# Attention output moved to feature-major tiles by transfers, expert choice taken quad by quad, shared products spread between scatters

### What is the reference?

```python
qkv = (x @ w_qkv).reshape(B, L, 3, H, HD)
q, k, v = rope(q), rope(k), v                     # per head
att = softmax(einsum('bhqd,bhkd->bhqk', q, k) * scale)
out = einsum('bhqk,bhkd->bhqd', att, v).reshape(B, L, D)
x = layernorm(x + out @ w_proj)
scores = sigmoid(x @ gate_w)
_, selected = top_k(scores + expert_bias, 2)
top = take_along_axis(scores, selected, 1); top = top / (top.sum(-1) + 1e-20)
shared = silu(x @ shared_gate_w) * (x @ shared_up_w) @ shared_down_w
routed = sum over e of comb[:, e] * (silu(g_e) * u_e @ experts_down[e])
x = layernorm(x + shared + routed)
```

### Which lines change?

The value tiles hold ones in their upper 16 columns instead of a single one and zeros, so that the accumulator has the sum in 16 partitions. SyncE's transfers gather output and sums into feature-major tiles, VectorE inverts the sums for two units at a time, and GpSimd multiplies. V is projected two tiles per bank. The norm stage reads the feature-major output directly, without a sorting copy, transposes or a loop; it chooses the experts four quads behind the norm, and loads the constants of the mixture. GpSimd runs two shared products before the scatters and the other six between them; the counting matmuls come first on TensorE.

```diff
-V_AT = [7, 10, 11, 12]
+V_AT = [7, 11]
...
-def turned_at(t):
-
-    return t > KT and t % KT == 1
+def divided_at(t):
+
+    return t > KT and t % KT == KT // 2 and (t // KT - 1) // 2 % 2 == 1
...
+            def place_out(half):
+                u, h = half // 2, half % 2
+                b, c = u // GROUPS, u // 2 % 2
+                cols = slice(h * HALF, (h + 1) * HALF)
+                sp.wait_ge(acc_copied, half + 1)
+                if u >= 4:
+                    sp.wait_ge(normalised, (u // 2 - 2) * 2 + h + 1)
+                for j in range(HG):
+                    to = (u % 2 * HG + j) * HD
+                    sp.dma_start(attn_t[to:to + HD, b, c, cols], acc_sb[h][j * VW:j * VW + HD, :]).then_inc(moved[h], 16)
+                    sp.dma_start(sums[c][to:to + HD, cols], acc_sb[h][j * VW + HD:(j + 1) * VW, :]).then_inc(moved[h], 16)
...
                 if u + 1 < UNITS:
                     load_k_stack(u + 1)
+                if u > 0:
+                    place_out(2 * u - 1)
...
+                place_out(2 * u)
                 if u + 1 < UNITS:
                     place_negmax(u + 1, 0)
+            place_out(2 * UNITS - 1)
...
-            def turn_out(half):
-                n = at["out", half]
-                pe.wait_ge(group_freed, n - (GROUP_RING - 1))
-                pe.wait_ge(acc_copied, half + 1)
-                for q in range(4):
-                    last = nc.tensor.transpose(maxima_ps[n % GROUP_RING][:, q * P:(q + 1) * P], acc_sb[:, q * P:(q + 1) * P], eye_f[:, :])
-                last.then_inc(group_filled, 1)
...
-            def normalise(half):
-                n = at["out", half]
-                dve.wait_ge(group_filled, n + 1)
-                out4 = maxima_ps[n % GROUP_RING][:, 0:HALF].rearrange("p (t g c) -> p t g c", g=HG, c=VW)
-                nc.vector.reciprocal(recip[half % 2][:, :, :], out4[:, :, :, HD]).then_inc(recip_done, 1)
-                dve.wait_ge(recip_done, half + 1)
-                dst = attn[:, half * (4 * HG * HD):(half + 1) * (4 * HG * HD)]
-                nc.vector.tensor_tensor(dst.rearrange("p (t g d) -> p t g d", g=HG, d=HD), out4[:, :, :, 0:HD],
-                                        recip[half % 2][:, :, :].unsqueeze(3).broadcast_to([P, 4, HG, HD]), ALU.mult).then_inc(group_freed, 1)
+            def invert(half):
+                u, h = half // 2, half % 2
+                cols = slice(h * HALF, (h + 1) * HALF)
+                dve.wait_ge(moved[h], (u + 1) * MOVED)
+                nc.vector.reciprocal(sums[u // 2 % 2][:, cols], sums[u // 2 % 2][:, cols]).then_inc(inverted, 1)
...
-                if turned_at(t):
-                    normalise(t // KT - 1)
+                if divided_at(t):
+                    invert(t // KT - 1)
...
+            def normalise(pair):
+                b, c = pair // 2, pair % 2
+                for h in range(2):
+                    cols = slice(h * HALF, (h + 1) * HALF)
+                    pool.wait_ge(inverted, pair * 2 + h + 1)
+                    nc.gpsimd.tensor_tensor(attn_t[:, b, c, cols], attn_t[:, b, c, cols], sums[c][:, cols], ALU.mult)\
+                        .then_inc(normalised, 1)
...
                     load_q_stack(u + 1)
+                if u >= 2 and u % 2 == 0:
+                    normalise(u // 2 - 1)
...
+            def choose(g):
...
+                then(nc.vector.tensor_tensor(biased[:, :, :], scores3, per_tile(bias_sb[:, :]), ALU.add))
+                for k in range(2):
+                    then(nc.vector.tensor_reduce(best[:, :], biased[:, :, :], AX.X, ALU.max))
+                    then(nc.vector.tensor_tensor(marks[:, :, :], biased[:, :, :], wide(best[:, :]), ALU.is_equal))
+                    then(nc.vector.tensor_tensor(marks[:, :, :], marks[:, :, :], per_tile(falling[:, :]), ALU.mult))
+                    then(nc.vector.tensor_reduce(best[:, :], marks[:, :, :], AX.X, ALU.max))
+                    then(nc.vector.tensor_tensor(choice.chosen[:, k, of_quad, :], per_tile(falling[:, :]), wide(best[:, :]), ALU.is_equal))
+                    if k == 0:
+                        then(nc.vector.scalar_tensor_tensor(biased[:, :, :], choice.chosen[:, 0, of_quad, :], -3.0e38, biased[:, :, :],
+                                                            ALU.mult, ALU.add))
+                nc.vector.tensor_tensor(choice.both_b[:, of_quad, :], choice.chosen[:, 0, of_quad, :], choice.chosen[:, 1, of_quad, :],
+                                        ALU.add).then_inc(chosen_done, 1)
+
+            for g in range(QUADS + 4):
+                if g < QUADS:
+                    normalise(g)
+                if g >= 4:
+                    choose(g - 4)
...
-            for q in range(QUADS):
+            for q in range(2):
                 multiply(q)
             pool.wait_ge(slots_set, 1)
...
                 for t in range(TILES):
+                    if k == 0 and t % 4 == 0 and 2 <= t // 4 + 1 < QUADS:
+                        multiply(t // 4 + 1)
                     nc.gpsimd.indirect_dma_start(rows_dram, bass.IndirectOffsetOnAxis(slots[:, k * TILES + t:k * TILES + t + 1], 0),
                                                  x1[:, t, :], None).then_inc(scattered[k], 16)
...
+            count()
             for q in range(QUADS + 1):
...
-                if q == 2:
-                    count()
```

More of the change, by code:

```diff
@@ L73, in extras_of @@
             found.append(("qk", 1, k))
-        if 1 <= k <= KT:
+        if 1 <= k <= KT // 2:
             found.append(("v", 0, k - 1))
@@ L156, in attention @@
         negmax_t = sb("negmax_t", [M_ROWS * HG * 4, P])
-        acc_sb = sb("acc_sb", [P, HALF])
-        recip = [sb(f"recip{p}", [P, 4, HG]) for p in range(2)]
+        acc_sb = [sb(f"acc_sb{p}", [P, HALF]) for p in range(2)]
+        sums = [sb(f"sums{c}", [P, L]) for c in range(2)]
         ids = sb("ids", [P, ROUTED_TILES], U32)
@@ L194, in attention @@
         acc_copied = sem("acc_copied")
-        recip_done = sem("recip_done")
+        moved = [sem(f"moved{h}") for h in range(2)]
+        inverted = sem("inverted")
+        normalised = sem("normalised")
         block = ctx.enter_context(nc.Block())
@@ L201, in attention @@
         PLACED = 2 * M_ROWS * 16
+        MOVED = 2 * HG * 16
+        attn_t = attn[:, :].rearrange("p (b c t) -> p b c t", b=B, c=2)
         @block.sync
@@ L302, in values @@
                     if t == 0:
-                        pe.wait_ge(v_cleared, 4)
+                        pe.wait_ge(v_cleared, 2)
                     if kt == 0 and t > 0:
@@ L324, in project_v @@
                 out = bank(at["v", b, tile])
-                for k in range(2):
-                    last = nc.tensor.matmul(out[:, 0:D], xt_sb[:, k, tile * P:(tile + 1) * P],
-                                            w_sb[:, k, :, 2 * HG * HD:3 * HG * HD], start=(k == 0), stop=(k == 1))
+                for n in range(2):
+                    for k in range(2):
+                        last = nc.tensor.matmul(out[:, n * D:(n + 1) * D], xt_sb[:, k, (2 * tile + n) * P:(2 * tile + n + 1) * P],
+                                                w_sb[:, k, :, 2 * HG * HD:3 * HG * HD], start=(k == 0), stop=(k == 1))
                 last.then_inc(bank_filled, 1)
@@ L409, in copy_acc @@
                 act.wait_ge(pv_done, (half + 1) * KT)
-                if half > 0:
-                    act.wait_ge(group_filled, at["out", half - 1] + 1)
-                nc.scalar.copy(acc_sb[:, :], acc_ps[:, :]).then_inc(acc_copied, 1)
+                if half >= 2:
+                    act.wait_ge(moved[half % 2], half // 2 * MOVED)
+                nc.scalar.copy(acc_sb[half % 2][:, :], acc_ps[:, :]).then_inc(acc_copied, 1)
             for c in range(2):
@@ L484, in _ @@
                 first_rope(h)
-            for t in range(-LEAD, ALL_STEPS + 2):
+            for t in range(-LEAD, ALL_STEPS + KT):
                 r = t + LEAD
@@ L535, in _ @@
             for p in range(2):
-                nc.gpsimd.memset(v_sb[p][:, :, :, :], 0.0).then_inc(v_cleared, 1)
+                nc.gpsimd.memset(v_sb[p][:, :, :, HD:VW], 1.0).then_inc(v_cleared, 1)
             load_q_stack(0)
-            pool.wait_ge(v_cleared, 2)
-            for p in range(2):
-                nc.gpsimd.memset(v_sb[p][:, :, :, HD:HD + 1], 1.0).then_inc(v_cleared, 1)
             for p in range(2):
@@ L554, in _ @@
                 clear_rows(u)
+            normalise(UNITS // 2 - 1)
             for p in range(2):
@@ L571, in in_turn, with attention_norm_router @@
         emit(j, j % slots, lambda l, j=j: j - l < n)
-def attention_norm_router(nc, x, w_proj, gate_w, eye, attn, x1, x1_t, router, load_shared, load_gate_up, load_down):
+def attention_norm_router(nc, x, w_proj, gate_w, eye, attn, x1, x1_t, router, choice, bias, before, iota_dram, result_ids,
+                          load_shared, load_gate_up, load_down):
     with ExitStack() as ctx:
@@ L584, in sem @@
             return ctx.enter_context(nc.semaphore(name))
```

(203 more changed lines are left out.)

56 lines of the change are left out of this document (12 added, 44 removed).

### What did one profiled run look like?

How to read it: one execution, slowest core, us unless ns; L and a number is a source line. 1 busy time by engine, 2 the same in 40 slices (tenths; PEclk the granted TensorE clock), 3 DMA queues, 4 the chain that set the end, 5 groups by cost and what they waited for, 6 DMA issues and landing times. The chain is left out here.

```text
span 1258.1 us, 21693 instructions
## 1 busy us (share of the span) xinstructions
PE 1039.5 (83%) x7794; PEld 511.5 (41%) x7795; DVE 850.0 (68%) x1173; ACT 725.6 (58%) x1435; POOL 489.0 (39%) x592
## 2 busy tenths in 40 slices
PE   1999999999999999999999999979892008999600
PEld 0433334443334343334343333348751007777500
DVE  3669888889888889887888899417382004445355
ACT  0148777778777778777777788833241002333235
POOL 5523342433532523533433440003126764555544
PEclk7669999999999999999999999989797558999955
DMA  5222331231430331430321331028102224444266
GB/s 145 42 35 61 94 61 50 70 60 37 113 65 31 69 74 39 102 82 31 69 64 49 65 80 42 2 62 280 29 4 71 96 101 139 151 138 149 93 197 203
DMA packets 66203, 105.21 MB, mean 84 GB/s; under 512 B 11840, under 2 KB 48064, under 8 KB 66112
## 3 DMA queue, kind: packets, MB, share of 16 engines
q1 hardware_dynamic: 50752, 61.94, 18.6%
q0 software_dynamic: 15360, 42.04, 11.8%
HBM read 36.76 MB, written 33.63 MB: 56 GB/s over the span
## 5 line engine op out<-in xcount | busy, mean ns | idle before, releaser
L454 DVE TENSOR_REDUCE negmax<-maxima_ps 128x1 f32<-128x1024 f32 x512 | 624.9, 1224 | 122.7 <-PE maxima_ps L290 119.4
L405 ACT ACTIVATE probs<-scores_ps 128x512 f32<-128x512 f32 x1024 | 557.2, 597 | 100.6 <-PE scores_ps L275 57.7
L290 PE MATMUL maxima_ps<-k_st,q_st 48*128 48x512 f32 x1024 | 374.5, 455 | 22.3 <-DMA k_st<-part 18.6
L275 PE MATMUL scores_ps<-q_st,k_st 50*128 50x512 f32 x1024 | 376.6, 447 | 0.0
L308 PE MATMUL acc_ps<-probs,v_sb 128*32 128x256 f32 x4096 | 328.7, 393 | 9.0 <-ACT acc_sb L412 8.6
L275 PEld LDWEIGHTS scores_ps<-q_st,k_st 50*128 50x128 f32 x1024 | 156.5, 186 | 203.3 <-ACT probs L405 158.8
L523 POOL DMA_DIRECT2D q_st<-part x192 | 96.0, 508 | 237.7 <-PE scores_ps L275 224.7
L290 PEld LDWEIGHTS maxima_ps<-k_st,q_st 48*128 48x128 f32 x1024 | 153.9, 189 | 33.9 <-issue 22.0
L308 PEld LDWEIGHTS acc_ps<-probs,v_sb 128*32 128x32 f32 x4096 | 81.7, 108 | 195.7 <-issue 115.6
L1059 ACT ACTIVATE gate<-bank 128x128 f32<-128x128 f32 x80 | 22.2, 277 | 150.1 <-PE bank L1002 150.1
L993 PE MATMUL bank<-idn,rows 128*128 128x128 f32 x160 | 31.4, 279 | 87.7 <-DMA rows<-rows_dram 87.4
(11 more groups left out here) (125 smaller groups left out, 947.7 us busy)
## 6 DMA issues: line engine op xcount, KB each, us to landing
q_st<-part POOLq DMA_DIRECT2D x192, 64.0 KB, 4.5
rows_dram<-blank POOLq DMA_DIRECT2D x16, 642.5 KB, 3.6
rows<-rows_dram SPq DMA_DIRECT2D x20, 514.0 KB, 3.8
k_st<-part SPq DMA_DIRECT2D x64, 128.0 KB, 5.1
routed<-out_dram SPq DMA_DIRECT2D x16, 512.0 KB, 6.1
swapped<-raw SPq DMA_DIRECT2D x60, 128.0 KB, 2.0
xt_sb<-in_x_t SPq DMA_DIRECT2D x4, 1024.0 KB, 5.0
k_st<-part SPq DMA_DIRECT2D x64, 64.0 KB, 5.2
```

Of the source, the lines that this page charges most:

```text
L275: nc.tensor.matmul(out[:, :], k_st[w % 2][base:base + ROWS + M_ROWS, n % 2, s % KT * P:(s % KT + 1) * P].bitcast(F32R), q_st[w % 2][base:b ...
L290: mm = nc.tensor.matmul(maxima_ps[n % GROUP_RING][:, kh * HALF:(kh + 1) * HALF], q_st[w % 2][base:base + ROWS, qt // 4, j % 2, qt % 4 * P: ...
L405: nc.scalar.activation(probs[t % PROBS][:, n, :], scores_ps[at["score", t, n] % RING][:, :], ACT.Exp, scale=SCALE).then_inc(bank_freed, 1)
L454: nc.vector.tensor_reduce(negmax[m // KT][:, group_head(m, i), m // 2 % 4:m // 2 % 4 + 1], maxima_ps[n % GROUP_RING][:, :], AX.X, ALU.max, ...
```

### What were the times without the change?

| | us |
|---|---|
| median of 3 runs | 1260.28 |
| profiled execution, its span | 1259.91, 1258.1 |
| TensorE busy | 1039.5 (83%) |
| VectorE busy | 850.0 (68%) |
| ScalarE busy | 725.6 (58%) |
| GpSimd busy | 489.0 (39%) |
| attention, to the last scaling of its output | 0 to 832.3 |
| norm and router: first sum, last row tile written | 845.7, 898.6 |
| choice of experts on VectorE, slots written | 913.2 to 923.8, 934.1 |
| scatters issued by GpSimd | 951.5 to 1035.1 |
| first routed tile | 1040.8 |

### What happened to the run time?

Change in run time: +4.6%.

The changed kernel takes 1317.83 us, the median of 4 runs (1314.41 to 1323.71), against 1259.7 us before, now the median of 4 runs: a ratio of 1.0465, 95% interval 1.0426 to 1.0505. Slower was forecast, but 58 us slower lies above the range of 1245 to 1285 us.

The account below looks back on a forecast made before the run. The prediction took TensorE and VectorE together to bound attention, so that holding VectorE holds TensorE. Terms of +7, +10, -3 and -4 us on the 1259.7 us before gave its 1269 us, range 1245 to 1285.

Parts of the forecast that it names:

- the end of attention: At attention's end, eight transfers, a reciprocal and a GpSimd product replace 1.5 us of transposes and scaling: +10 us.
- stall TensorE for all 3.3 us: In attention, half of the fourteen reciprocals among maxima stand in plain steps and stall TensorE for 3.3 us each.
- about 1.4 us: In attention, the other reciprocals overlap a projection of 1.9 us and stall TensorE for about 1.4 us each.
- together 33 us: All stalls of TensorE by the fourteen reciprocals among maxima in attention: 7 x 4.7 = 33 us.
- +7: Attention itself: stalls of 33 us added, transposes of 26 us removed, +7 us.
- +10: End of attention: transfers, one reciprocal and one GpSimd product instead of transposes and scaling, +10 us.
- -3: Start of the norm stage: it begins without sorting and transposing, -3 us.
- -4 us: Scatters begin after the second shared product instead of the eighth, but six products move between them: -4 us.
- The size of the reciprocal: In attention, a reciprocal of 512 columns on VectorE was estimated at 3.3 us, some 6 ns a column.
- The transposes: In attention, the accumulator's transposes are removed: 0.85 us each, 26 us for 31.
- The strongest way to the other side: Wide reciprocals in attention cost only 0.7 us, the stalls vanish, 1238 us; faster as a whole was given 0.2.
- Norm, choice and scatters: After attention: norm start -3 us; choice 26 us instead of 10.6 us, paid for by the saved constants wait; scatters -4 us.

### Why was the prediction wrong?

Slower was forecast, 1269 us (1245 to 1285), and 1317.83 us were measured. The direction and most terms held; the half clock after a wait was left out, and the end of attention was priced too low.

**The main cause: each long wait on TensorE was followed by a halved clock.** VectorE's new reciprocal of 128x512 takes 3.35 us, and TensorE can fill only two maxima buffers meanwhile, so at eight of the reciprocals it stands idle for 2.39 us. At the latest 2 us after the end of that wait its granted clock has gone from 1.00 to 0.50, 1.2 instead of 2.4 GHz, and it stays there for 7 to 24 us. Half a step of attention then takes 2.16 us instead of 1.23 us. In the profiled execution the eight stretches at half clock add up to 129 us in attention (from the granted clock in windows of 5 us), which cost an estimated 129 x (1 - 1.23 / 2.16) = 56 us. That is about the whole measured loss of 58 us; the other losses and gains nearly cancel. With every second reciprocal moved, so that all but the last pair fell on steps where TensorE also projects queries and keys, the waits of these fell to 0.31 to 0.55 us, the clock stayed at 1.00 until 700 us, and the kernel took 1261.94 us. With reciprocals of 16 columns it took 1235.47 us, and the kernel before, given only the reciprocals, took 6.8% longer.

The Trainium skill, page "TensorE: Matmul & The Clock Gate", section "Part 1: The HAM clock gate", says that the throttled clock is the default and that activity releases it; the trace agrees in that the granted clock was 0.50 behind each of the eight waits of 2.39 us and came back to 1.00 while TensorE was busy. For modeling, the same section of the Trainium skill puts the penalty of the ramp below 1% of a typical kernel's span; the stretches in the middle of this kernel cost by the estimate above 56 of 1317.83 us, 4.2%, and for this kernel the measurement decides.

**Where the sum failed.** The prediction priced a held VectorE at what TensorE waits ("stall TensorE for all 3.3 us", "about 1.4 us", together 33 us) and let TensorE go on afterwards at the pace of before. The waits measured were smaller than that: 8 x 2.39 + 6 x 0.47 = 22 us, since the two buffers and each projection hide more than was counted. What a wait does to the clock behind it, though, was no term of the sum, and its 56 us are more than twice the waits. The prediction's terms as written (+7, +10, -3 and -4 us) come to 1270 us, not 1269; that is of no weight.

**What held.** The size of the reciprocal: 3.3 us was worked out from one of 32 columns, and 3.35 us was measured. The transposes: 26 us were to be saved, and with the wide reciprocals away attention ended 28.8 us earlier. The strongest way to the other side, cheap reciprocals and 1238 us, came close to the 1235.47 us of the kernel with reciprocals of 16 columns; its condition did not hold, as the wide ones cost 3.35 us.

**The end of attention** was to cost 10 us and cost 18.2 us. Transfers, reciprocal and product went as worked out. Left out were 8.9 us between GpSimd's last product and the next stage. With that product on VectorE the gap was 0.6 us, so GpSimd needs the time after its last work before the stage can end; why it does is open. In the kernel before, 79.8 us lay between GpSimd's last work in attention and the next stage, and nothing waited for it.

**Norm, choice and scatters** were to give 3 us at the start and 4 us after it, and gave 3.5 and 11.7 us. The choice per quad costs 3.3 us, 26 us for eight, as predicted. The first scatter came 84 us after the first sum instead of 106. Most of that is GpSimd's products for the shared expert, of which two instead of eight stand before it: it is issued 0.3 us behind the last write of the slots, where before the slots were written at 934.1 us and the first scatter was issued at 951.5 us, 17 us later. Besides, writing the normalised rows of a quad fell from 2.08 to 1.38 us for the six of eight quads beside which GpSimd had sorted, 4 us. 10 us of the lead went back while the products ran between the scatters.

### What carries over to other kernels?

Price a stall of TensorE in a tightly filled loop at the wait and at the slower stretch behind it: look whether the granted clock is 1.00 through the loop, and ask what an operation that holds another engine for several microseconds does to it. Such an operation belongs where TensorE has work of its own that does not wait for it, or in pieces, which was not tried here; moving every second one by six steps won 56 us. A wait of over 2 us was followed by the half clock every time, but some shorter ones were too, so look at the clock itself after the move. Where a stage ends on all engines, an engine whose way out is long should get its last work early.

### What did the runs show of the hardware beyond what was expected?

TensorE's clock does not always fall at the same point. In the changed kernel one wait ended at 475.90 us, the matmuls with the values at 476.56 us still took 0.64 us, and the next ones at 477.83 us took 1.08 us; after five of the eight waits the first matmul already took 0.79 us instead of 0.50, so the clock had fallen in the wait. How long the half clock then lasts varies from one stretch to the next, 7 to 24 us for the same stall. The times of the kernels with such stalls spread, 1314.41 to 1323.71 us, against 1235.12 to 1236.30 us for the kernel with short reciprocals; that the varying stretches are the reason is likely, not shown.

A wait need not be over 2 us. In the kernel before with only the reciprocals added, waits of 1.32 to 1.33 us (three of three) and 1.58 us (two of two) were followed by the half clock, and so was one of 0.58 us, but not another of 0.58 us, nor one of 0.60 and one of 1.16 us. With the reciprocals moved, the waits of 0.31 to 0.55 us kept the clock at 1.00, and one of 1.11 us, soon after another, was followed by some 34 us at 0.50. What decides below 2 us stays open.

GpSimd took 8.93 us from its last product in attention to its first instruction of the next stage, in the changed kernel and in that with short reciprocals alike. VectorE's reciprocal took 3.35 us for 512 columns and 0.35 us for 32, which is 6.25 ns for each further column.
